# A chunk's sorted rows fetched twice instead of copied by ScalarE, in a two-layer decoder kernel

### Which function is being tuned?

```python
x = _layernorm(x + _L0_attn_ref(x, ...))          # gated linear attention and an FFN
x = _layernorm(x + _L0_xattn_ref(x, ctx, ctx, ...))
x = _layernorm(x + _L0_ffn_ref(x, ...))           # 8 experts, one for a token
# second half
x = _layernorm(x + _L1_attn_ref(x, ...))          # selective scan, 512 channels x 16 states
x = _layernorm(x + _L1_xattn_ref(x, ctx, ctx, ...))
x = _layernorm(x + _L1_ffn_ref(x, ...))           # gated FFN, four products of width 1024
...
def _L1_attn_ref(x, in_proj_w, ...):
    xz = x @ in_proj_w.T
    x_branch, z_branch = jnp.split(xz, 2, axis=-1)
    ...                                           # convolution over 4 tokens, silu
    dt = jax.nn.softplus(dt_lr @ dt_proj_w.T + dt_proj_b)
    y = _selective_scan(x_conv, dt, A, B_ssm, C_ssm, D_param)   # h = exp(dt*A)*h + dt*u*B; y = sum(h*C)
    y = y * jax.nn.silu(z_branch)
    return y @ out_proj_w.T
```

### Which lines change?

The rows of a chunk are fetched twice. The first fetch goes to `xb_in` for the transposes, is issued at the beginning of GpSimd's turn, and waits only for the transposed rows of the chunk before (`xT`) and for the positions; SyncE loads these positions at the beginning of its turn. The second fetch goes straight to `x_res`, which becomes one number wider, and is issued behind the layer norm's small steps on GpSimd; VectorE's residual waits for it. The indices get buffers of their own (`pos_r` for the second fetch, `pos_s` for the first half's scatter). ScalarE's copy `keep_x` goes with its two semaphores.

```diff
--- before.py
+++ after.py
@@ -173,6 +173,8 @@
         keep = alloc(top, "keep", [P, NCH + 1])
         pos_c = alloc(top, "pos_c", [P, TT])
         pos_i = alloc(top, "pos_i", [P, TT], mybir.dt.uint32)
+        pos_r = alloc(top, "pos_r", [P, TT], mybir.dt.uint32)
+        pos_s = alloc(top, "pos_s", [P, TT], mybir.dt.uint32)
         pos_t = alloc(top, "pos_t", [P, TT])
         no_pos = alloc(top, "no_pos", [P, TT])
         kz = alloc(top, "kz", [P, KD, HPT, KEYS])
@@ -643,7 +645,7 @@
             halo = alloc(lb, "halo", [P, KI, TAPS - 1])
             h_carry = alloc(lb, "h_carry", [P, KI, NST])
             keep_c = alloc(lb, "keep_c", [P, 1])
-            x_res = alloc(lb, "xb_res", [P, TT, D])
+            x_res = alloc(lb, "xb_res", [P, TT, ROW])
             y_1 = alloc(lb, "xb_1", [P, TT, D])
             xd_r = alloc(lb, "xd_r", [P, CH], BF16)
             xd_f = alloc(lb, "xd_f", [P, CH])
@@ -662,7 +664,7 @@
             softplus = xbuf[:, :, TAPS - 1:]
             s_c, s_c_out, s_cs = sem("c_rows_landed"), sem("c_rows_out"), [sem(f"c_spread_{i}") for i in range(2)]
 
-            M = Stage("scan", None, 0, dict(var=1, rstd=1, xn=1, xT=1, x_in_free=1, res=1, xb=1, conv=1, u=1, xd=1, soft=1,
+            M = Stage("scan", None, 0, dict(var=1, rstd=1, xn=1, xT=1, xb=1, conv=1, u=1, xd=1, soft=1,
                                             dt=1, y0=1, dA=NST, scanned=NST, hc=NST, y=1, z=1, zs=1, yz=1), lb)
             wb.update((n, alloc(lb, "sb_" + n, [P, *WB[n]])) for n in ("f_w1", "f_w2"))
             h0 = alloc(lb, "h0", [P, KH, CH])
@@ -698,7 +700,7 @@
             ring_8 = body_ring("turn_8", NCH - 1, 1, ring_7, True, False, False)
             plan = [(f"c{j}", "act", 1) for j in range(NP)] + [(f"d{j}", "act", 1) for j in range(NP)]
             ring_end = make_ring("end", plan + [("fo", "dve", 1), ("left out", None, 3)], 4, RING, NCH - 1, 1, ring_8)
-            s_xb, s_pos_in, s_kv_b, s_stored_b = sem("B_x_in"), sem("B_pos_in"), sem("B_kv_in"), sem("B_stored")
+            s_xb, s_xr, s_pos_in, s_kv_b, s_stored_b = sem("B_x_in"), sem("B_x_again"), sem("B_pos_in"), sem("B_kv_in"), sem("B_stored")
 
         def first_stage_over(eng):
 
@@ -861,10 +863,10 @@
 
                 def turn(it, prev=True, nxt=True, hidden=False):
                     c = it - 1
+                    if nxt:
+                        pos_in(it + 1)
                     c_spread(it, 1)
                     c_spread(it, 2)
-                    if nxt:
-                        pos_in(it + 1)
                     if hidden:
                         pairs_stored(sp, 2 * PAIRS)
                     for k in range(3, 7):
@@ -980,20 +982,22 @@
                     F.s["xn"].wait(pool, c, 1)
                     F.s["resid"].by(pool.tensor_tensor(out=x_b2[:], in0=x_b2[:], in1=F.r[:], op=ALU.add))
 
-                def index(pos):
+                def index(dst, pos, last=None):
 
                     pool.tensor_tensor(out=pos_t[:], in0=pos[:], in1=no_pos[:], op=ALU.add)
+                    if last is not None:
+                        pool.tensor_copy(last[:], dst[:])
                     pool.drain()
-                    pool.tensor_copy(pos_i[:], pos_t[:])
+                    pool.tensor_copy(dst[:], pos_t[:])
 
                 def scatter(c):
 
                     X.s["pos"].wait(pool, c, 1)
                     X.s["sig"].wait(pool, c, 1)
-                    index(pos_f)
+                    index(pos_s, pos_f)
                     pool.drain()
                     for i in range(TT):
-                        pool.indirect_dma_start(rows_dram[:, :], bass.IndirectOffsetOnAxis(pos_i[:, i:i + 1], 0), x_2[:, i, :],
+                        pool.indirect_dma_start(rows_dram[:, :], bass.IndirectOffsetOnAxis(pos_s[:, i:i + 1], 0), x_2[:, i, :],
                                                 None).then_inc(s_sent, 16)
 
                 def pair_norm(q):
@@ -1038,13 +1042,21 @@
                 def gather(c):
 
                     if not isinstance(c, int) or c:
-                        SM["x_in_free"].wait(pool, c - 1, 1)
+                        SM["xT"].wait(pool, c - 1, 1)
+                        if not isinstance(c, int) or c > 1:
+                            pool.wait_ge(s_xr, (c - 1) * (TT * 16))
                     pool.wait_ge(s_pos_in, c * 16 + 16)
-                    index(pos_c)
+                    index(pos_i, pos_c, None if isinstance(c, int) and c == 0 else pos_r)
                     pool.drain()
                     for i in range(TT):
                         pool.indirect_dma_start(xb_in[:, i, :], None, rows_dram[:, :],
                                                 bass.IndirectOffsetOnAxis(pos_i[:, i:i + 1], 0)).then_inc(s_xb, 16)
+
+                def gather_again(c, rows):
+
+                    for i in range(TT):
+                        pool.indirect_dma_start(x_res[:, i, :], None, rows_dram[:, :],
+                                                bass.IndirectOffsetOnAxis(rows[:, i:i + 1], 0)).then_inc(s_xr, 16)
 
                 def skip_term(c):
 
@@ -1083,14 +1095,15 @@
 
                 def turn(it, prev=True, scan=True, nxt=True):
                     c = it - 1
+                    if nxt:
+                        gather(it + 1)
                     if scan:
                         skip_term(it)
                         states(it, range(0, 2))
                     M.ln_pool(pool, c, 1, eps=eps)
                     if scan:
+                        gather_again(it, pos_r if nxt else pos_i)
                         states(it, range(2, 3))
-                    if nxt:
-                        gather(it + 1)
                     attn_residual(c)
                     if scan:
                         states(it, range(3, 5))
@@ -1120,6 +1133,8 @@
                 X.scale_pool(pool, c, 0)
                 X.scale_pool(pool, c, 1)
                 gather(1)
+                first_stage_over(pool)
+                gather_again(0, pos_r)
                 skip_term(0)
                 X.ln_pool(pool, c, 1)
                 states(0, range(0, 2))
@@ -1402,8 +1417,8 @@
 
                 def scan_out(c):
                     ps = Y.ring.filled(dve, c, "mo")
-                    SM["res"].wait(dve, c, 1)
-                    dve.tensor_tensor(two(ps), two(ps), x_res[:], ALU.add)
+                    dve.wait_ge(s_xr, c * (TT * 16) + TT * 16)
+                    dve.tensor_tensor(two(ps), two(ps), x_res[:, :, 0:D], ALU.add)
                     dve.drain()
                     M.moments_dve(dve, two(ps), eps=False)
 
@@ -1707,15 +1722,6 @@
 
                 SM, SY = M.s, Y.s
 
-                def keep_x(c, before=None):
-                    act.wait_ge(s_xb, c * (TT * 16) + TT * 16)
-                    if before is not None:
-
-                        SM["var"].wait(act, before, 1)
-                    SM["res"].by(act.activation(x_res[:], xb_in[:, :, 0:D], ACT.Copy))
-
-                    SM["x_in_free"].by(act.drain())
-
                 def x_moved(c, ring, rc):
                     ps = ring.filled(act, rc, "xTm")
                     ring.free(act.activation(M.xT[:], two(ps), ACT.Copy), "xTm")
@@ -1828,7 +1834,6 @@
                         carries(it, range(0, 1))
                         decays(it, range(4, 5))
                         carries(it, range(1, 2))
-                        keep_x(it, c)
                     if prev:
                         scale_in(c, "c", h1, "v_s3", [1])
                     if scan:
@@ -1917,7 +1922,6 @@
                 X.exp_act(act, c, 0, 0)
                 x_moved(0, pre_ring, 0)
                 X.exp_act(act, c, 0, 1)
-                keep_x(0)
                 X.exp_act(act, c, 1, 0)
                 conv_in(0, pre_ring, 0)
                 X.exp_act(act, c, 1, 1)
```

### Where does the old version spend its time?

One profiled execution on the slowest core, in us unless ns is written; L12 is line 12 of the kernel. 1 busy time (PEld: TensorE's weight loads), 2 busy tenths in 40 slices (PEclk: granted clock), 3 DMA queues, 4 the chain that ended last, 5 costly groups with the idle time before them and its releaser, 6 DMA issues. The chain is left out here.

```text
span 1970.5 us, 25248 instructions
## 1 busy us (share of the span) xinstructions
PE 1596.6 (81%) x7536; PEld 1349.5 (68%) x7536; DVE 1161.5 (59%) x2159; ACT 872.2 (44%) x1723; POOL 834.5 (42%) x607
## 2 busy tenths in 40 slices
PE   6789999959796965444498989989899899889887
PEld 5568878848685844333377768767777687677776
DVE  3254564544444557677977778678686886852110
ACT  2232432424242435564465555646556556632221
POOL 1011121111211224657858567486585775860000
PEclk9889999979898986676798999989999899999998
DMA  6720000020302012332230100110001001000000
GB/s 244 305 88 14 3 11 14 3 75 4 91 3 64 12 52 81 110 108 62 89 116 28 26 16 18 23 27 20 21 21 25 21 13 27 23 15 0 1 6 6
DMA packets 72918, 92.92 MB, mean 47 GB/s; under 512 B 38476, under 2 KB 51840, under 8 KB 71440
## 3 DMA queue, kind: packets, MB, share of 16 engines
q1 hardware_dynamic: 67856, 68.92, 12.2%
q10 hardware_dynamic: 3456, 18.95, 2.4%
q0 software_dynamic: 1536, 4.21, 0.7%
HBM read 63.93 MB, written 28.11 MB: 47 GB/s over the span
## 5 line engine op out<-in xcount | busy, mean ns | idle before, releaser
L291 PE MATMUL psum<-h,sb_f_h 128*128 128x256 f32 x2048 | 458.0, 384 | 19.1 <-DVE xmlp_p L395 7.0
L291 PEld LDWEIGHTS psum<-h,sb_f_h 128*128 128x128 f32 x2048 | 392.2, 193 | 75.9 <-ACT h L1809 9.1
L1062 POOL TENSOR_TENSOR hc<-hs,cs 128x1024 f32<-128x1024 f32 x128 | 301.4, 2354 | 209.6 <-DVE hs L1393 190.2
L1393 DVE TENSOR_TENSOR_SCAN hs<-hs,h_carry,psum 128x256 f32<-128x256 f32 x512 | 340.6, 728 | 56.8 <-ACT hs L1771 42.5
L1067 POOL TENSOR_TENSOR y<-y,hc 128x1024 f32<-128x1024 f32 x128 | 301.0, 2352 | 22.1 <-issue 22.1
L1771 ACT ACTIVATE hs<-dt,sb_v_alog 128x256 f32<-128x256 f32 x512 | 216.1, 496 | 8.6 <-POOL hc L1062 5.4
L1802 ACT ACTIVATE h<-psum,sb_v_s 128x256 f32<-128x256 f32 x128 | 53.5, 469 | 266.6 <-PE psum L291 265.9
L1386 DVE TENSOR_TENSOR psum<-wdt,psum 128x1024 f32<-128x1024 f32 x128 | 156.5, 1222 | 13.0 <-PE psum L2261 3.0
L291 PE MATMUL psum<-xmlp_xT,sb_f_w 128*128 128x256 f32 x512 | 123.1, 405 | 9.3 <-ACTq L280 8.1
L291 PEld LDWEIGHTS psum<-xmlp_xT,sb_f_w 128*128 128x128 f32 x512 | 103.9, 204 | 27.4 <-ACT xmlp_xT L274 7.2
L291 PE MATMUL psum<-attnffn_xT,sb_a_Wk 128*128 128x256 f32 x256 | 65.8, 403 | 25.0 <-PEq L129 16.1
(11 more groups left out here) (264 smaller groups left out, 2994.6 us busy)
## 6 DMA issues: line engine op xcount, KB each, us to landing
rows_dram<-xg ACTq DMA_DIRECT2D x24, 771.0 KB, 10.2
cs<-c_dram SPq DMA_DIRECT2D x64, 256.0 KB, 3.4
we<-in_e_W SPq DMA_DIRECT2D x32, 384.0 KB, 3.5
sb_f_h<-in_f_h SPq DMA_DIRECT2D x16, 512.0 KB, 6.2
xg<-rows_dram SPq DMA_DIRECT2D x32, 128.5 KB, 2.9
rows_dram<-xo SPq DMA_DIRECT2D x32, 128.0 KB, 3.5
sb_f_w<-in_f_w SPq DMA_DIRECT2D x3, 1024.0 KB, 8.2
x_in<-in_x SPq DMA_DIRECT2D x8, 256.0 KB, 2.9
```

What stands on the lines that cost most here:

```text
L291: last = pe.matmul(ps[:, j * CH:(j + 1) * CH], w[:, k, m * P:(m + 1) * P], rhs[:, k, :], start=k == 0, stop=k == kt - 1)
L1062: SM["hc"].by(pool.tensor_tensor(out=hc[:], in0=hs[:, n % HS], in1=cs[:, k % 2, n % 2].unsqueeze(1).to_broadcast([P, KI, CH]), op=ALU.mult))
L1393: ins = dve.tensor_tensor_scan(h[:, j, :], h[:, j, :], b_n[:, j, :], h_carry[:, j, n:n + 1], ALU.mult, ALU.add)
```

### How fast was the old version?

| | |
|---|---|
| median of three runs | 1973.4 us (1971.51 to 1977.86) |
| the profiled execution | 1972.22 us, span 1970.5 us |
| TensorE matmul busy | 1596.6 us (81%) |
| VectorE busy | 1161.5 us (59%) |
| ScalarE busy | 872.2 us (44%) |
| GpSimd busy | 834.5 us (42%) |

### What was predicted before the run?

The prediction took TensorE to pace the second half: closing its 5.3 us hole in six turns leaves 20 to 32 us, second fetches and clock take back a few, so 23 us less was expected: 1951 us, range 1941 to 1963 us.

### What happened to the run time?

The kernel now needs 0.56% less time.

The changed kernel took 1962.63 us (median of five runs, 1958.08 to 1965.62) against 1973.4 us for the kernel before (five runs as well, 1970.79 to 1977.86): a ratio of 0.9944, 95% interval 0.9924 to 0.9963. It is 10.8 us faster, less than half of the 22.4 us that were forecast; 1962.63 us lies just inside the slow end of the range given, 1941 to 1963 us. The profiled execution of the changed kernel took 1961.29 us, with a span of 1959.6 us.

What follows compares the result with a forecast made beforehand.

Steps and rivals of the forecast that it cites:

- TensorE paces the second half, and its longest hole is the wait for the rows: Second half: TensorE has 115 us of matmuls per 129.5 us turn and waits 5.3 us for rows ahead of four transposes.
- The fetch at the turn's begin falls into GpSimd's idle time and lands in time: Beginning of GpSimd's turn, idle for 13.5 us: rows should lie ready early, closing the 5.3 us hole in six turns.
- GpSimd comes to the first attention tile some 3 us earlier, so that TensorE's wait for it grows by about 2 us: At normalising the attention weights: GpSimd perhaps 3 us earlier, not 5; TensorE's 2.67 us wait grows by about 2 us.
- That leaves 3.3 to 5.3 us in each of six turns: Gain in the six turns with a next chunk: 3.3 to 5.3 us each, 20 to 32 us together.
- The clock takes something back: TensorE's clock, already at 0.95, with TensorE packed closer: with the extra second fetches it takes back a few us.
- The second fetches of the first and last chunk take back a few us: First and last chunk: their second fetches, together with the clock, take back a few of the 20 to 32 us.
- If GpSimd paces the turn, the new fetches are paid and the hole reopens as a wait for GpSimd: Rival: some 2.3 us paid in each of eight chunks, kernel about 1990 us; slower by over 0.3% given 0.03.

### Why the prediction got the direction and not the size

The main cause of the 10.8 us: with the rows of the next chunk fetched at the beginning of GpSimd's turn, TensorE's wait of 5.3 us for them is gone, and GpSimd comes to the first of the turn's two tiles of attention weights about 2.4 us earlier. TensorE waits for GpSimd at that tile in both kernels, so it is these 2.4 us a turn, 11.5 us in turns 2 to 6, that arrive, and not the 5.3. The last scan turn, which had nothing to gain, became 3.4 us longer by the second fetch. With the first fetch back behind the third state, and the second right behind it, the wait was 5.56 us again and the kernel 0.8% slower than the one before. With the second fetch moved to the end of GpSimd's turn, on one chip, the kernel took 1955.1 us, the change 1963.7 and the kernel before 1974.1 us.

- *TensorE paces the second half, and its longest hole is the wait for the rows.* The hole was there, 5.15 to 5.32 us in turns 2 to 6. But up to the first attention tile it was GpSimd that released TensorE, with the change as before it: TensorE's transposes of the tile start 1.3 us after GpSimd begins to normalise it in both. In turn 1 the wait for the rows was 3.94 us, so the six waits were 30.2 us and not 32. And there TensorE is busy for only 68.8 us, against 87.2 for GpSimd and 95.6 for VectorE: its wait for the rows went, its two waits for GpSimd grew from 5.74 and 4.91 to 7.74 and 8.36 us, and the turn went from 118.81 to 117.05 us only.
- *The fetch at the turn's begin falls into GpSimd's idle time and lands in time.* Right: GpSimd's idle time ahead of its first product fell from 13.5 to 8.1 us, and in turns 1 to 6 the transposes wait for nothing. In turn 4 the two fetches were issued by 1257.1 us and land 2.8 us after their issue, and the transposes began at 1286.0 us.
- *GpSimd comes to the first attention tile some 3 us earlier, so that TensorE's wait for it grows by about 2 us.* Nearly right in turn 4: 2.4 us earlier (38.37 us into the turn for 40.73), and the wait grew from 2.67 to 4.39 us. In turns 2 and 3, where TensorE came to the tile later, the wait stayed at 2.53 and 2.71 us, and the tile still started 2.1 and 2.3 us earlier.
- *That leaves 3.3 to 5.3 us in each of six turns.* This step failed. TensorE already waited for GpSimd at the tile, so up to there a turn could gain no more than GpSimd did, 3 us by the prediction's own estimate and 2.4 us as measured; the 5.3 us at the upper end would have needed a tile that was ready whenever TensorE came. Turns 2 to 6 gave 2.6 us each (2.20, 3.12, 2.94, 3.13 and 1.75), turn 1 gave 1.8: 14.9 us and not 20 to 32. Ahead of the tile the time of the closed hole went into waits: besides the one for GpSimd, 2.09 us for VectorE, which was in a state's scan when the scores arrived, and 0.70 us for ScalarE's queries. In turn 4 these three and the hole add up to 7.98 us before (5.31 + 2.67) and 7.18 us after (0.70 + 2.09 + 4.39).
- *The clock takes something back.* It did not in turns 2 to 6: in turn 4 the granted clock went from 0.95 to 0.97, and the same 538 matmuls were busy for 112.88 us instead of 115.22. Of these 2.3 us 1.8 fell ahead of the tile (31.05 us for 32.83), where they only lengthened the wait for GpSimd. In the last scan turn the clock did take something back, as the next item says.
- *The second fetches of the first and last chunk take back a few us.* The term was named but lay inside a "few" that also held the clock. The last scan turn has no next chunk, so no hole to close, but it has the second fetch: it went from 119.48 to 122.90 us. Without the second fetches of chunks 1 to 7 it was 119.49 us, and with them at the end of GpSimd's turn 120.06, so nearly all of these 3.4 us come from the fetch at its crowded place. Its first tile started 1.85 us later (38.93 us into the turn for 37.08); the rest came behind it, where the granted clock was 0.94 for 0.98. Turn 1, with the second fetch of the first chunk ahead of it, began 0.39 us later.
- *If GpSimd paces the turn, the new fetches are paid and the hole reopens as a wait for GpSimd.* This rival, given as the way to a slower kernel, was half true: it holds up to the first attention tile, and there the part of the hole that GpSimd did not gain did reopen as a wait for GpSimd. It does not hold for the whole turn, and the kernel became faster. A third fetch beside the second made TensorE's wait 7.06 us instead of 4.39 and the kernel 0.9% slower than the one before. With the second fetch moved to the end of GpSimd's turn TensorE's wait was 1.13 us.

The Trainium skill, in "Perfetto Trace Analysis", section "DMA Instruction — SWDGE (GPSIMD)", says that the profiler ends such an instruction where the last descriptor has been generated, not where the data has moved. The trace agrees: a fetch occupies GpSimd for 0.94 to 1.08 us and lands some 2.8 us after its issue, and it was the first of these two times that was paid at the tile: two more fetches there brought GpSimd to it 2.8 us later.

What stays open is the clock's part. With the second fetch at the end the first tile of turn 4 started 1.58 us earlier than with the change, yet the turn was only 0.6 us shorter. Between the two tiles it gained another 1.89 us (24.67 us for 26.56, at a granted clock of 1.00 for 0.90) and behind the second tile it lost 2.89: the same 269 matmuls were busy there for 58.55 us instead of 55.66, with TensorE idle for 4.9 us in both. What made the clock fall there in one kernel and not in the other was not tried. So the gain up to the first tile is explained, and the few us that the clock adds or takes behind it are only measured.

### What carries over to other kernels?

A wait that is removed from an engine is worth only what the next wait on the same engine leaves of it. Follow the engine past the hole to where it next waits for another: the gain up to there is what that other engine gains, here 2.4 of 5.3 us. A transfer that GpSimd issues costs what issuing takes, and it costs that where it stands in GpSimd's queue, so put it where that queue is idle, even if the data is then fetched later than it could be. Count turns one by one: the last turn of a pipeline can have the cost without the gain, and the first can have another bottleneck.

### What did the runs show of the hardware?

Turn 4, always the same 538 matmuls, had them busy for 115.22 us (before), 112.88 (the change), 115.09 (the second fetch at the end) and 113.53 us (no second fetch after chunk 0), with TensorE idle for 14.55, 13.95, 11.16 and 12.40 us: less idle time did not bring the higher clock with it. Behind the second attention tile the change and the fetch at the end differ by 2.9 us of busy time, and all of it lies in 64 matmuls, which start behind the same wait of 1.20 us, 108.4 and 104.9 us into the turn:

```profile
1372.35 14.21 PE L293 MATMUL psum<-xmlp_xT,sb_f_w 128*128 128x256 f32 x64 [1.20 <-ACTq L282]
```
```profile
1366.30 17.10 PE L293 MATMUL psum<-xmlp_xT,sb_f_w 128*128 128x256 f32 x64 [1.20 <-ACTq L282]
```

The granted clock in the stretch from 102 to 114 us of the turn was 1.00 with the change and 0.72 with the fetch at the end. In the changed kernel the four transposes took 0.60 us and the eight score products 2.33 us, where they had taken 1.11 and 3.90 us behind the 5.3 us wait:

```profile
1298.82 3.90 PE L331 MATMUL psum<-kz,xmlp_qT 128*128 128x308 f32 x8
```

These are the two levels, 1.2 and 2.4 GHz; the granted clock in the stretch from 1296 to 1303 us of the kernel before was 0.56:

```profile
1296.00:1303.00 7.00, 5.08 (x15) 3.77 (x16) 2.38 (x5) 2.86 (x8) 6.37 (x4) 0.56 0.25 57
```

The Trainium skill, in "TensorE: Matmul & The Clock Gate", section "HAM oscillation — how this bites in real kernels", tells of kernels that wait for a DMA and then start at the low clock each time, and reckons the cost as half of the time spent low. By that rule and the clocks of the two turns (0.95 of 129.77 us, 0.97 of 126.83 us, both rounded to 0.01, which is 0.6 us each way) an estimate is 6.5 - 3.8 = 2.7 us; the busy times of turn 4 differ by 2.3 us, so the trace agrees within that rounding.

Also, the same binary of the kernel before took 1963.4 us on one chip and 1974.1 us on another (1973.4 us in the first measurement), as much as the effect that was studied.
